# Graph network kernel: 17 parked chunks instead of 25, an earlier destination pass, loops written out

## The edit

17 chunks of x rows are parked instead of 25: three ahead of `mean1` and six ahead of `mean2`, one each after chunks 20 and 36 of both passes, four ahead of the direct gathers of `dst`. 32 chunks are gathered directly instead of 24. Chunks of `dst` stand one slot further in the ring, and the first loads of `dst` are issued during the last chunks of `mean2`. The lookups of `dst` stand two and three chunks ahead of the chain instead of nine and ten, and behind it in each step. In `mean1` and `mean2` VectorE's scan leads by two chunks instead of three, after scaling and the dense addition. Every loop is written out (`run` is gone), and some semaphores are merged or split.

```diff
-        NPARK = -(-NC // 2)
+        NPARK = 17
+        PARKED = [2 * i for i in range(NPARK)]
...
-            first = {"mean1": 0, "mean2": 12}[phase]
-            after = {-1: 3, U - 1: 3} | {k: 1 for k in range(13, NC, 6)}
-            order, at = {}, first
-            for k in sorted(after):
-                order[k] = [parking(i) for i in range(at, at + after[k])]
-                at += after[k]
+            order, at = {}, {"mean1": 0, "mean2": 5, "dst": 13}[phase]
+            for k, n in {"mean1": ((-1, 3), (20, 1), (36, 1)), "mean2": ((-1, 6), (20, 1), (36, 1)), "dst": ((-1, 4),)}[phase]:
+                order[k] = [parking(i) for i in range(at, at + n)]
+                at += n
             return order
+
+        def in_ring(c):
+
+            return At("dstx", 0, c.index() + 1, per=NC + 1)
...
-            added.end(sp, "dense")
-            m_stored.end(sp, "mean2")
 
             def pl_load(c):
-                sp.wait_ge(u2_done.of(c), u2_done.after(c, U))
-                hold(sp, "sp")
-                sp.wait_ge(added.of(c), added.after(c, U))
-                hold(sp, "sp")
+                if c.index() < U:
+                    read = At("mean2", 0, 3 * c.index() + 3)
+                    sp.wait_ge(m_seg.of(read), m_seg.after(read))
+                    sp.wait_ge(m_stored.of(c), m_stored.after(At("mean2", 0, c.index())))
+                    hold(sp, "sp")
+                else:
+                    if c.index() == U:
+                        m_stored.end(sp, "mean2")
...
-            unrolled("dst", [(11, low_load), (6, parked_load), (4, pl_load)], NC)
+            unrolled("mean2", [(6, flag_load), (DENSE + 8, second(x_load)), (6, parks_stored("mean2")), (1, prod_store), (DENSE, second(x_store)),
+                               (0, early(pl_load, 40, 5)), (0, early(parked_load, 41, U))], NC)
+            added.end(sp, "dense")
+            unrolled("dst", [(5, parks_stored("dst")), (5, low_load), (6, later(parked_load, U)), (4, later(pl_load, 5))], NC)
...
-            park_gather(parking(NPARK - 1))
+            for one in parks_behind("dst")[-1]:
+                park_gather(one)
...
             def look_up(c):
                 pe.wait_ge(look_hot.of(c), look_hot.after(c))
                 pe.wait_ge(look_done.of(c), look_done.after(c, 2 if c.phase == "mean0" else 1))
+                if c.phase == "dst" and c.index() == 0:
+                    m_scaled.end(pe, "mean2")
...
-            m_scaled.end(pe, "mean2")
-
-            run(pe, "dst", [(9, look_up), (4, chain_t), (3, chain_1), (2, chain_2), (1, chain_y)], NC)
+
+            unrolled("dst", [(4, chain_t), (3, chain_1), (2, chain_2), (1, chain_y), (2, look_up)], NC)
...
-                    run(dve, f"mean{i}", [(3, mean_seg), (1, mean_scale), (DENSE + 1, dense(add_x)), (DENSE, dense(norm))], NC)
+                    unrolled(f"mean{i}", [(1, mean_scale), (DENSE + 1, dense(add_x)), (2, mean_seg), (DENSE, dense(norm))], NC)
 
             x_out.end(dve, "dense")
-            run(dve, "dst", [(10, look_hot_rows), (9, look_take), (1, add_gathered), (0, norm)], NC)
+            unrolled("dst", [(1, add_gathered), (3, look_hot_rows), (2, look_take), (0, norm)], NC)
```

More of the change, by code:

```diff
@@ L81, in _had @@
                 break
-            had += -(-(chunks - slot) // self.n)
+            had += self._count(chunks, slot, None)
             if name == phase:
@@ L85, in _had, with _count @@
         return had
+    def _count(self, chunks, slot, upto):
+        if isinstance(chunks, list):
+            return len([i for i in chunks if i % self.n == slot and (upto is None or i <= upto)])
+        return -(-(chunks - slot) // self.n)
     def of(self, c):
@@ L92, in after @@
         assert ago % self.n == 0
+        for name, chunks in self.phases:
+            if name == c.phase and isinstance(chunks, list):
+                slot = c.slot(self.n)
+                return (self._had(c.phase, slot, False) + self._count(chunks, slot, c.index()) - ago // self.n + self.credit) * self.by
         return (c.use(self.n) + (self._had(c.phase, c.slot(self.n), False) + 1 - ago // self.n + self.credit)) * self.by
@@ L108, in end, with unrolled @@
             eng.wait_ge(self.sems[slot], (self._had(phase, slot, True) + self.credit) * self.by)
-def run(eng, phase, stages, count, to_end=True, middle=None):
+def unrolled(phase, stages, count, middle=None):
     stages = [(*one, count)[:3] for one in stages]
-    whole = min(chunks - 1 - lead for lead, _, chunks in stages) // U
-    def single(s):
+    for s in range(-max(lead for lead, _, _ in stages), count):
+        if s == 0 and middle:
+            middle()
         for lead, f, chunks in stages:
             if 0 <= s + lead < chunks:
[L121 to L140, removed]
+                f(At(phase, (s + lead) // U, (s + lead) % U, s + lead == chunks - 1))
 def take(ap, start, n):
@@ L177, in gnn_kernel @@
     attended = dram("attended", (EP, D))
-    parked = dram("x_at_dst", (-(-NC // 2), P, TPC * D))
+    parked = dram("x_at_dst", (17, P, TPC * D))
     prod_table = [dram(f"mean_product{i}", (EP + ZEROS, D)) for i in range(3)]
@@ L327, in gnn_kernel @@
         CONST = 10
+        LOADED = 16 * (len(W_FILES) + H + 3)
         go = sem("go")
@@ L332, in gnn_kernel @@
         w_loaded = sem("w_loaded")
-        small_loaded = sem("small_loaded")
         dve_step = sem("dve_step")
@@ L339, in gnn_kernel @@
         turned = sem("turned")
-        keys_out, near_in, rows_out = sem("keys_out"), sem("near_in"), sem("rows_out")
+        keys_moved, rows_out = sem("keys_moved"), sem("rows_out")
         keys_made, flags_made = sem("keys_made"), sem("flags_made")
@@ L371, in gnn_kernel @@
         MEANS = [(f"mean{i}", NC) for i in range(3)]
-        NPARK = -(-NC // 2)
+        NPARK = 17
+        PARKED = [2 * i for i in range(NPARK)]
+        DIRECT = [("dstx", [i + 1 for i in range(NC) if i not in PARKED])]
         PARK = [("park", NPARK)]
@@ L378, in gnn_kernel @@
         ATT2, ATT3 = [("attend", 2 * NC)], [("attend", 3 * NC)]
-        gathered = signal("gathered", U, 64, MEANS + ATT, 0)
-        dst_in = signal("dst_in", 4, 64, [("dst", NC - NPARK)], 0)
+        gathered = signal("gathered", U, 64, MEANS + DIRECT + ATT, 0)
         m_turned = signal("m_turned", 2, 1, MEANS)
@@ L388, in gnn_kernel @@
         x_in = signal("x_in", U, 16, NODES + REST)
-        pl_in = park_out = signal("pl_in_or_park_out", U, 48, PARK + DST)
+        pl_in = signal("pl_in", U, 48, DST)
+        park_out = signal("park_out", 2, 16, PARK)
         t_done, t_kept = signal("t_done", 2, 1, CHAIN), signal("t_kept", 2, 1, CHAIN)
@@ L399, in gnn_kernel @@
         n_done = signal("n_done", 2, 1, CHAIN)
-        x_out = parked_in = signal("x_out_or_parked_in", 4, 16, [("dense", NN), ("dst", NPARK), ("attend", NN)])
+        x_out = signal("x_out", 4, 16, NODES)
+        parked_in = signal("parked_in", 4, 16, PARK)
         e_done, e_out = signal("e_done", 1, 1, ATT), signal("e_out", 2, 16, ATT)
@@ L519, in _ @@
             for h in range(H):
-                sp.dma_start(wexp_rows[HD * h:HD * (h + 1), :], Wexp[h:h + 1, :].to_broadcast([HD, H])).then_inc(small_loaded, 16)
+                sp.dma_start(wexp_rows[HD * h:HD * (h + 1), :], Wexp[h:h + 1, :].to_broadcast([HD, H])).then_inc(w_loaded, 16)
             for i, b in enumerate((bl0, bl1)):
-                sp.dma_start(bcol[:, i:i + 1], b.rearrange("(p a) -> p a", a=1)).then_inc(small_loaded, 16)
-            sp.dma_start(b2[:, :], bl2.rearrange("(a n) -> a n", a=1).to_broadcast([P, D])).then_inc(small_loaded, 16)
+                sp.dma_start(bcol[:, i:i + 1], b.rearrange("(p a) -> p a", a=1)).then_inc(w_loaded, 16)
+            sp.dma_start(b2[:, :], bl2.rearrange("(a n) -> a n", a=1).to_broadcast([P, D])).then_inc(w_loaded, 16)
             for i in range(2):
@@ L534, in _ @@
             for w in range(2):
-                sp.dma_start(key_row[w][1:SORT + 1].rearrange("(p f) -> p f", f=LINE), keyf[:, w, :]).then_inc(keys_out, 16)
-            sp.wait_ge(keys_out, 32)
+                sp.dma_start(key_row[w][1:SORT + 1].rearrange("(p f) -> p f", f=LINE), keyf[:, w, :]).then_inc(keys_moved, 16)
+            sp.wait_ge(keys_moved, 32)
             sp.wait_ge(zero_out, 16 * (4 + 2 * ZEROS // P))
@@ L539, in _ @@
                 for side in range(2):
-                    sp.dma_start(near[:, w, side, :], key_row[w][2 * side:2 * side + SORT].rearrange("(p f) -> p f", f=LINE)).then_inc(near_in, 16)
+                    sp.dma_start(near[:, w, side, :], key_row[w][2 * side:2 * side + SORT].rearrange("(p f) -> p f", f=LINE)).then_inc(keys_moved, 16)
             sp.wait_ge(low_made, 1)
@@ L575, in prod_store @@
                 sp.dma_start(sorted_rows(prod_table[int(c.phase[-1])], c), prod[:, c.slot(4), :, :]).then_inc(m_stored.of(c), 16)
-            run(sp, "mean0", [(LAG + 3, flag_load), (2, low_load), (LAG, prod_store)], NC)
```

(97 more changed lines are left out.)

## What the kernel has to compute

```python
def _sage_conv(x, src, dst, Wl, bl, Wr):
    summed = segment_sum(x[src], dst, N_NODES)
    cnt = segment_sum(ones, dst, N_NODES)
    mean = summed / maximum(cnt, 1.0)[:, None]
    return mean @ Wl.T + bl + x @ Wr.T
...
h = relu(_sage_conv(x, src, dst, Wl0, bl0, Wr0))
h = relu(_sage_conv(h, src, dst, Wl1, bl1, Wr1))
x = layernorm(x + _sage_conv(h, src, dst, Wl2, bl2, Wr2))
...
q, k, v = (x @ Wq)[src], (x @ Wk)[dst], (x @ Wv)[dst]
attn = einsum('ehd,ehd->eh', q, (k + edges @ Wek) * scale) @ W_exp
attn = segment_softmax(attn, src)
agg = segment_sum(attn * (v + edges @ Wev), src)
out = layernorm(x + ((x @ Wv) - agg) @ W_out)
```

## The kernel as it stood

| what | value |
|---|---|
| time, median of three runs | 2542.1 us (2539.62 to 2543.8) |
| profiled execution's own time | 2539.86 us |
| its span in the trace | 2538.1 us |
| GpSimd (POOL) busy | 1755.0 us, 69% |
| TensorE (PE) busy | 1743.3 us, 69% |
| VectorE (DVE) busy | 1716.6 us, 68% |
| ScalarE (ACT) busy | 1139.1 us, 45% |
| share of GpSimd in the chain that ended last | 38%, and 19% "issue" |

### Profiler output for the unedited kernel

One profiled execution on the slowest core, in us unless ns is written; L12 is line 12 of the kernel. 1 busy time (PEld: TensorE's weight loads), 2 busy tenths in 40 slices (PEclk: granted clock), 3 DMA queues, 4 the chain that ended last, 5 costly groups with the idle time before them and its releaser, 6 DMA issues.

```text
span 2538.1 us, 40507 instructions
## 1 busy us (share of the span) xinstructions
PE 1743.3 (69%) x9906; PEld 1246.3 (49%) x9906; DVE 1716.6 (68%) x5656; ACT 1139.1 (45%) x2655; POOL 1755.0 (69%) x1778
## 2 busy tenths in 40 slices
PE   4655666998878988867778756888878877860000
PEld 2325665666645665546656545555555555540000
DVE  7777887787757777756676644989888878870000
ACT  7961111555535555313333325767666666640000
POOL 0037777777777777717777777777777777766776
PEclk7558999999989999878899877999999999985555
DMA  0016766776767576565666624454555545433221
GB/s 23 1 49 151 168 163 164 211 213 178 220 179 206 169 225 194 158 159 147 168 175 167 190 85 135 154 156 152 148 150 156 143 145 152 141 95 114 90 90 51
DMA packets 374366, 370.40 MB, mean 146 GB/s; under 512 B 47379, under 2 KB 289950, under 8 KB 374210
## 3 DMA queue, kind: packets, MB, share of 16 engines
q1 hardware_dynamic: 317762, 259.71, 34.8%
q0 software_dynamic: 56448, 109.10, 16.8%
HBM read 239.45 MB, written 135.79 MB: 148 GB/s over the span
## 4 chain that ended last, share of the span: by engine, by line
POOL 38%; issue 19%; DVE 19%; PE 12%; DMA 5%; ACT 5%; DVEq 1%; SPq 0%; POOLq 0%; ACTq 0%
POOL GX L698 20%; POOL hsrc L698 6%; POOL out_dram L765 6%; POOL park L720 3%; PE bank L948 2%; DMA GX<-in_x_dram,col_i 2%; DVE stats L1372 2%; ACT normed L1042 2%; ACT normed L1043 2%; PE bank L874 2%; POOL x_prime L765 2%; PE bank L795 2%; PE bank L878 1%; DVE hsrc L1523 1%; PE bank L919 1%
## 5 line engine op out<-in xcount | busy, mean ns | idle before, releaser
L698 POOL DMA_INDIRECT GX<-mean_product,lookup x392 | 414.8, 1058 | 119.5 <-issue 118.6
L698 POOL DMA_INDIRECT GX<-in_x_dram,col_i x196 | 186.2, 950 | 210.6 <-issue 209.4
L874 PE MATMUL bank<-h,wt 128*128 128x512 f32 x588 | 308.9, 636 | 1.0 <-ACT h L1056 0.7
L1072 ACT ACTIVATE logv<-mv,eps 128x4 f32<-128x4 f32 x245 | 72.2, 295 | 486.5 <-DVE mv L1377 486.4
L765 POOL DMA_INDIRECT x_prime<-normed,col_i x196 | 197.0, 1005 | 118.9 <-DVE normed L1388 65.9
L765 POOL DMA_INDIRECT out_dram<-XN,col_i x196 | 193.1, 985 | 75.8 <-issue 49.0
L698 POOL DMA_INDIRECT GX<-in_edge_attr_dram,col_i x196 | 187.6, 957 | 61.7 <-issue 59.3
L698 POOL DMA_INDIRECT hsrc<-x_prime,lookup x196 | 188.9, 964 | 59.7 <-issue 59.7
L698 POOL DMA_INDIRECT hsrc<-x_prime,col_i x196 | 185.6, 947 | 59.7 <-issue 59.7
L1410 DVE TENSOR_TENSOR_SCAN seg<-flag,seg,hsrc 128x512 f32<-128x512 bf16 x98 | 126.4, 1290 | 120.2 <-ACT hsrc L1087 116.5
L894 PEld LDWEIGHTS bank<-wt,h 128*128 128x128 f32 x1176 | 151.8, 193 | 49.9 <-issue 48.0
(11 more groups left out here) (219 smaller groups left out, 4621.9 us busy)
## 6 DMA issues: line engine op xcount, KB each, us to landing
mean_product<-prod SPq DMA_DIRECT2D x147, 256.0 KB
hsrc<-mean_product SPq DMA_DIRECT2D x147, 256.0 KB, 4.9
XN<-in_x_dram SPq DMA_DIRECT2D x98, 256.0 KB
x_prime<-normed SPq DMA_DIRECT2D x98, 256.0 KB, 3.3
XN<-x_prime SPq DMA_DIRECT2D x98, 256.0 KB
out_dram<-normed SPq DMA_DIRECT2D x98, 256.0 KB, 2.5
flag<-same_dst_row SPq DMA_DIRECT2D x147, 128.0 KB, 4.5
XN<-low_row SPq DMA_DIRECT2D x98, 128.0 KB
```

Source lines behind the costliest of these rows:

```text
L698: pool.indirect_dma_start(buf[:, c.slot(U), t, :], None, table, bass.IndirectOffsetOnAxis(ap=cols[:, at:at + 1], axis=0)).then_inc(sig.of( ...
L874: last = pe.matmul(psum[:, :], wt[:, T_R[i], :], before[:, c.slot(2), :], start=True, stop=not dst_phase)
```

## A guess before measuring

The prediction took GpSimd's queue of indirect DMAs to bound the kernel, so that only its idle time could shrink. From 2542 us it took 46 for the border, added 10 for waiting, took 2 for loops: 2504 us, range 2486 to 2526.

## Measured

The edit cost 28.3% of the run time.

The kernel after takes 3260.03 us (median of four runs, 3254.85 to 3266.39) against 2540.86 us before: the ratio is 1.283, 95% interval 1.28 to 1.2859. It is 719 us slower.

The account below looks back on a forecast made before the run.

Parts of the forecast that it names:

- GpSimd's queue bounds the kernel: From 160.12 to 1089.99 us GpSimd issues indirect DMAs, each about 0.95 us plus 0.30 us gap; only idle time can shrink.
- GpSimd stays the limit in the mean passes: Mean passes: GpSimd needs about 5.7 us a chunk without a park, TensorE 5.4 and VectorE 4.7, so GpSimd should stay limit.
- In the destination pass lookups behind the last matmul cost 10 us of new waiting: Destination pass: scaling and normalizing wait for a lookup put behind the last matmul, taken as 10 us of new waiting.
- At the border between the mean passes and the destination pass the first scatter is ready 31 us sooner and idle time falls from 47.7 to 2 us: Border before the destination pass: first scatter some 31 us sooner, three more parks fill 15 us, a gain of 46 us.
- Loops written out give 2 us: All loops: writing them out takes pauses from TensorE that GpSimd hides, a gain of 2 us.
- The strongest way to the other side: Lookup's 1.86 + 1.71 us enters the 34-chunk loop, TensorE limits parts of mean passes: over 50 us, 2552 us; slower 0.07.
- The direction, faster: Whole kernel: faster by over 0.2% at chance 0.88, within 0.2% at 0.05, slower at 0.07.
- the sum: Whole kernel: 2542 - 46 (border) + 10 (destination pass waiting) - 2 (loops) = 2504 us.

## Afterwards

### Why the prediction was wrong

The forecast was 2504 us (2486 to 2526), faster; the kernel took 3260.03 us, 719 us more than before (ratio 1.283, 1.28 to 1.2859).

**The main cause is waiting that the new order of work makes between in-order engines, at two places: 409 us of it in the two mean passes, 293 us in the destination pass.** In the mean passes the scan was moved both behind the dense addition and one chunk nearer to its use. The addition waits for TensorE's last matmul of the step, the first matmul of TensorE's next step waits for the scan, and so TensorE and VectorE work in turn: 10.6 us a step. With the scan alone put back the kernel took 2850.93 us, 409 us less. In the destination pass the load of the lookup's row waits for the hot rows that VectorE now makes in the same step and after the dense addition. The loads of the mean products stand behind it in SyncE's order, four chunks ahead of the chain, and came too late: TensorE waited 340.4 us for them, and product loads left 16.8 us apart. With these loads alone moved to six chunks ahead the kernel took 2966.62 us, 293 us less. With both it took 2556.37 us, 0.55% above the kernel before (0.38 to 0.71%): 704 of the 719 us.

Step by step:

- *GpSimd's queue bounds the kernel.* Right for the kernel before, which issued indirect DMAs without a pause from 160 to 1090 us. The count of indirect DMAs stayed the same too (1764). One reading was short: a gather of the mean passes took 1.06 us on average, not 0.95 us.
- *GpSimd stays the limit in the mean passes, because TensorE is busy 5.4 us and VectorE 4.7 us a chunk and GpSimd needs 5.7 us.* This step failed, and it is 409 us of the miss. Busy times say how short a step may be if the engines overlap, not that they do. The new place of the scan ended the overlap: the step became 10.6 us, and GpSimd stood 434.5 us in passes where it had not stood at all, mostly for ring slots and 63.1 us for a slot of the park tile. The forecast never followed who waits for the scan and behind whom it stands, though the diff shows that move.
- *In the destination pass lookups behind the last matmul cost 10 us of new waiting.* This failed, and it is another 293 us of the miss. GpSimd's idle time rose from 15.2 to 326.3 us. The 10 us was not far off for all that is left without the late loads: with the product loads moved ahead and the lookups left where they are, idle time was 31.9 us, 16.7 more than before. What was not seen is the third in-order queue: a load on SyncE that waits for VectorE holds back all loads behind it.
- *At the border between the mean passes and the destination pass the first scatter is ready 31 us sooner and idle time falls from 47.7 to 2 us.* The direction was right, the size was not. In the kernel with the scan put back and the product loads moved ahead the first scatter came 57.5 us after the last gather of the mean passes, 68.3 us before: 10.8 us sooner. The pause is 21.22 us, and the parks moved to the border between the two mean passes met a wait of 20.63 us for a free slot of the park tile. So the two borders together gave back about 6 us (47.7 - 21.2 - 20.6), where 46 had been forecast.
- *Loops written out give 2 us.* Near: alone they gave 4.8 us (ratio 0.9978, 0.9968 to 0.9989).
- *The strongest way to the other side: the lookup in the loop of 34 chunks and TensorE as limit, 2552 us.* It pointed at the right stage, and at TensorE in the mean passes, but priced the lookup's own 3.6 us, where the wait behind it cost some 8 us a chunk, and it missed the loop through the scan. Its 2552 us lies 48 us above the forecast, not over 50, and was not worked out from the 34 chunks.
- *The direction, faster.* With both waits out of the way it depends on the scan. With the scan just as before, the kernel was 0.55% slower than before. With the product loads moved ahead and the scan three chunks ahead but behind the addition, the kernel took 2527.95 us against 2540.35 us for the kernel before, and with the scan two ahead and first 2530.92 us, in one run each: a gain of 9 to 12 us, where the sum said 38.

The Trainium skill, in "PSUM — Partial Sum Buffer", section "Engine vs sequencer instructions", says that the queues of ScalarE, VectorE and GpSimd are strict FIFO and that TensorE's matmuls start in program order. The trace agrees: ScalarE had written rows for a later scan by 641.93 us, yet the scan of the chunk before it stood behind the addition until 646.83 us. Had the forecast followed that order for the scan, the loop of the mean passes could have been read off the diff.

A part of the added time is the clock. In a window of `mean1` TensorE's granted clock, a mean over its two levels of 1.2 and 2.4 GHz, was 0.83 of full speed against 1.00 with the scan put back, and a step held 7.1 us of busy TensorE (66.64 us for 281 matmuls, 30 to a step) against 5.4 us (97.06 us for 537). So, as an estimate from these two windows, about 1.7 us of the 5 us a step came with the lower clock. The scan's place alone brought the clock back to 1.00, so it fell with the waiting. In the destination pass it was 0.70, and 0.86 with the product loads moved ahead.

Not isolated: the start of the first gather moved from 160.12 to 164.12 us; with the loops alone written out it was 160.92 us. So some 3 us of it come from another part of the change, perhaps from TensorE waiting for all small loads before it turns the weights; this wasn't tried. Nor is the rest of 14 us in the kernel with both changed traced to single causes beyond the park wait and the longer gathers told below.

### What to carry to other kernels

Before moving a stage within a step of a software pipeline, follow the loop: what does it now stand behind on its engine, whose last work of this step does that wait for, and does that engine's first work of the next step need the result? A later place or a smaller lead alone may even help (2528 and 2531 us here, against 2556 us with the scan first and three ahead, the product loads moved ahead in all three); both together took away the step that hid the wait and cost 409 us. Treat the queue that issues loads as one more in-order engine: a load with a late condition delays every load behind it, so give those behind it leads that cover that condition plus their landing time. Busy shares prove no slack for a changed order. And look at what runs on VectorE when GpSimd issues: as told below, moving the scan alone changed the time by about 1% (25 and 28 us of 2556).

### What the runs showed that was not expected

- Straight code was no burden. The kernel before with all loops written out ran at 0.9978 of its time (0.9968 to 0.9989), and TensorE's pauses at eight places, 5.3 us each on average (42.6 us in all, the longest 7.7 us) shrank to at most 0.6 us. The Trainium skill, in "Runtime: NRT & Kernel Launch", section "Instruction fetch mechanics", says that a taken branch outside the current window forces a fetch before execution goes on, and that kernels prefer unrolling for it. The trace agrees, as the pauses go with the loops. GpSimd issued without a pause meanwhile, and the whole kernel became only 4.8 us shorter.
- VectorE's scan lengthens GpSimd's gathers. A mean gather took 1058 ns on average before and 958 ns after: the slower kernel has the shorter issue. Of the 392 in the kernel before, 58 took over 1.1 us, up to 1.9 us; every one of them began while a scan (1.27 us) ran and ended 0.75 us after that scan. The 263 that no scan overlapped took 946 ns on average, at most 1069 ns. In the kernel after only 8 took over 1.1 us, since few gathers are issued during its scans. So part of what bounded the kernel before came from the scan beside it. With the product loads moved ahead, the scan's place set the sum of these gathers: 419.4 us with the scan three ahead and first (kernel 2556 us), 398.7 us with two ahead and first (2531 us), 392.0 us with three ahead and behind the addition (2528 us). Why the scan does this wasn't tried.
